# A layer norm moved between three engines: VectorE makes x1 in 128-wide instructions, ScalarE normalises x, GpSimd only adds beta

### What is the reference?

```python
h = relu(layernorm(x))
aggregated = segment_sum(relu([h[src], h[dst], edge_attr] @ msg_W1 + msg_b1) @ msg_W2 + msg_b2, dst)
updated = relu([h, aggregated] @ upd_W1 + upd_b1) @ upd_W2 + upd_b2
t = h + updated
x1 = x + (t - mean(t)) * rsqrt(var(t) + 1e-5) * gamma + beta
# second round: the same shape of work on relu(layernorm(x1)), added to x1
```

### What was edited?

VectorE makes x1 from t in two passes of four 128-wide instructions: `scale` computes (t - mean) * gamma in place, `shift` multiplies by 1/sd and adds x + beta. It does so for node groups and for edge groups. The normalisation and ReLU of a node group's x goes from VectorE to ScalarE (so t is now a plain add), and x + beta of a node group goes from VectorE to GpSimd. ScalarE no longer normalises t, GpSimd no longer multiplies by gamma nor makes x1. VectorE's output add moves to the head of its step.

```diff
 # ScalarE, step
-                    norm(node_norms, b.ring(2), 1, n_that[g.ring(2)], n_t[g.ring(2)]).then_inc(N["that"], 1)
+                g = i + 1
+                if g.inside(NG):
+                    norm(node_norms, b.ring(2), 0, n_xn[g.ring(4)], n_x[g.ring(4)], ACT.Relu).then_inc(N["xn"], 1)
...
-                    norm(edge_norms, e.ring(2), 2, a_that[0], a_t[0]).then_inc(A["that"], 1)
 # VectorE, new functions
+            def scale(norms, r, stream, t):
+                for j in range(TILES):
+                    c = stream * TILES + j
+                    last = dve.scalar_tensor_tensor(out=tile(t, j), in0=tile(t, j), scalar=norms.stats[r][:, c, 1:2],
+                                                    in1=gamma_b, op0=ALU.subtract, op1=ALU.mult)
+                return last
+            def shift(norms, r, stream, dst, src, xb):
+                for j in range(TILES):
+                    c = stream * TILES + j
+                    last = dve.scalar_tensor_tensor(out=tile(dst, j), in0=tile(src, j), scalar=norms.rstd[r][:, c:c + 1],
+                                                    in1=tile(xb, j), op0=ALU.mult, op1=ALU.add)
+                return last
 # VectorE, step
+                g = i + -7      # moved here from behind the edge normalisations
+                    dve.tensor_tensor(n_out[g.ring(2)][:, :], o_ps[:, :], n_x1[g.ring(8)][:, :], ALU.add
+                                      ).then_inc(N["out"], 1)
                 b = i + 1
                     invert(node_norms, b.ring(2), N["link"], b.done).then_inc(N["norms"], 1)
-                g = i + 1
-                    norm(node_norms, b.ring(2), 0, n_xn[g.ring(4)], n_x[g.ring(4)]).then_inc(N["xn"], 1)
+                g = i + -2
+                    scale(node_norms, b.ring(2), 1, n_t[g.ring(2)]).then_inc(N["s"], 1)
...
+                if q == 0 and f.inside(EG):
+                    scale(edge_norms, e.ring(2), 2, a_t[0]).then_inc(A["s"], 1)
+                if q == 1 and f.inside(EG):
+                    dve.wait_ge(A["xb"], f.done)
+                    shift(edge_norms, e.ring(2), 2, a_new[0], a_t[0], a_xb[f.ring(2)]).then_inc(A["new"], 1)
...
-                    dve.scalar_tensor_tensor(out=n_t[g.ring(2)][:, :], in0=n_xn[g.ring(4)][:, :], scalar=0.0,
-                                             in1=d_ps[:, :], op0=ALU.max, op1=ALU.add).then_inc(N["t"], 1)
+                    dve.tensor_tensor(n_t[g.ring(2)][:, :], d_ps[:, :], n_xn[g.ring(4)][:, :], ALU.add).then_inc(N["t"], 1)
+                g = i + -2
+                    dve.wait_ge(N["xb"], g.done)
+                    shift(node_norms, b.ring(2), 1, n_x1[g.ring(8)], n_t[g.ring(2)], n_xb[g.ring(4)]).then_inc(N["x1"], 1)
...
-                    dve.tensor_tensor(tiles(n_xb[g.ring(4)]), tiles(n_x[g.ring(4)]), beta_b.unsqueeze(1).broadcast_to([P, TILES, P]),
-                                      ALU.add).then_inc(N["xb"], 1)
 # GpSimd, step
-                    over_tiles(n_scaled[s], n_that[s], gamma_b, ALU.mult).then_inc(N["scaled"], 1)
-                    pool.tensor_tensor(n_x1[g.ring(8)][:, :], n_scaled[s][:, :], n_xb[g.ring(4)][:, :], ALU.add
-                                       ).then_inc(N["x1"], 1)
+                g = i
+                    pool.wait_ge(n_x_in[g.ring(4)], ring_landed(g, 4))
+                        pool.wait_ge(N["x1"], (g + -4).done)
+                    over_tiles(n_xb[g.ring(4)], n_x[g.ring(4)], beta_b, ALU.add).then_inc(N["xb"], 1)
...
-                    over_tiles(a_scaled[0], a_that[0], gamma_b, ALU.mult).then_inc(A["scaled"], 1)
-                    pool.tensor_tensor(a_new[0][:, :], a_scaled[0][:, :], a_xb[f.ring(2)][:, :], ALU.add
-                                       ).then_inc(A["new"], 1)
```

More of the change, by code:

```diff
@@ L184, in build @@
         n_out, n_x1n = take(2), take(2)
-        n_t, n_that, n_scaled, n_xb = take(2), take(2), take(2), take(4)
+        n_t, n_xb = take(2), take(4)
         n_hT, n_uT, n_h1T, n_v0T, n_v1T = take(2), take(2), take(2), take(2), take(2)
@@ L190, in build @@
         a_mT, a_sum, a_uT = take(1), take(2), take(1)
-        a_t, a_that, a_scaled, a_new, a_same = take(1), take(1), take(1), take(1), take(1)
+        a_t, a_new, a_same = take(1), take(1), take(1)
         n_taken[0] = 0
@@ L228, in build @@
         W = sems("folded", "pe dve rows_in")
-        N = sems("n", "stats link sd norms xn hT_ps hT u_ps uT d_ps t that scaled xb x1 "
-                      "x1n h1T_ps h1T v0_ps v1_ps v0T v1T o_ps out")
+        N = sems("n", "stats link sd norms xn hT_ps hT u_ps uT d_ps t xb x1 "
+                      "s x1n h1T_ps h1T v0_ps v1_ps v0T v1T o_ps out")
         n_x_in, n_x1_stored, n_out_stored = slot_sems("n_x_in", 4), slot_sems("n_x1_stored", 8), slot_sems("n_out_stored", 2)
-        A = sems("a", "stats link sd norms xsn xdn s_ps d_ps sT dT m_ps mT sum u_ps uT o_ps xb t that scaled new")
+        A = sems("a", "stats link sd norms xsn xdn s_ps d_ps sT dT m_ps mT sum u_ps uT o_ps xb t s new")
         a_idx_in, a_xs_in, a_xd_in, a_attr_in = (slot_sems(f"a_{w}_in", 2) for w in ("idx", "xs", "xd", "attr"))
@@ L665, in root, with norm @@
                 return act.activation(norms.sd[r][:, :], norms.sumsq[r], ACT.Sqrt, bias=eps[:, :], scale=1.0 / D)
-            def norm(norms, r, stream, dst, src):
+            def norm(norms, r, stream, dst, src, then=ACT.Identity):
                 for j in range(TILES):
                     c = stream * TILES + j
-                    last = act.activation(tile(dst, j), tile(src, j), ACT.Identity,
+                    last = act.activation(tile(dst, j), tile(src, j), then,
                                           bias=norms.shift[r][:, c:c + 1], scale=norms.rstd[r][:, c:c + 1])
@@ L704, in step @@
                     act.wait_ge(N["norms"], b.done)
-                g = i + -2
+                g = i + 1
                 if g.inside(NG):
-                    if (g + -2).inside(NG):
-                        act.wait_ge(N["scaled"], (g + -2).done)
-                    norm(node_norms, b.ring(2), 1, n_that[g.ring(2)], n_t[g.ring(2)]).then_inc(N["that"], 1)
+                    norm(node_norms, b.ring(2), 0, n_xn[g.ring(4)], n_x[g.ring(4)], ACT.Relu).then_inc(N["xn"], 1)
                 g = i + -4
@@ L860, in step @@
                 q, e = i.quarter()
[L861 to L864, removed]
-                g = i + 1
-                if g.inside(NG):
-                    norm(node_norms, b.ring(2), 0, n_xn[g.ring(4)], n_x[g.ring(4)]).then_inc(N["xn"], 1)
[L868 to L875, removed]
                 g = i + -7
@@ L882, in step @@
                                       ).then_inc(N["out"], 1)
+                b = i + 1
+                if b.inside(NG + 5):
+                    dve.wait_ge(N["sd"], b.done)
+                    invert(node_norms, b.ring(2), N["link"], b.done).then_inc(N["norms"], 1)
+                g = i + -2
+                if g.inside(NG):
+                    scale(node_norms, b.ring(2), 1, n_t[g.ring(2)]).then_inc(N["s"], 1)
+                if q == 0 and e.inside(EG + 2):
+                    dve.wait_ge(A["sd"], e.done)
+                    invert(edge_norms, e.ring(2), A["link"], e.done).then_inc(A["norms"], 1)
+                f = e + -2
+                if q == 0 and f.inside(EG):
+                    scale(edge_norms, e.ring(2), 2, a_t[0]).then_inc(A["s"], 1)
+                if q == 1 and f.inside(EG):
+                    dve.wait_ge(A["s"], f.done)
+                    if (f + -1).inside(EG):
+                        dve.wait_ge(a_stored[0], ring_landed(f + -1, 1))
+                    dve.wait_ge(A["xb"], f.done)
+                    shift(edge_norms, e.ring(2), 2, a_new[0], a_t[0], a_xb[f.ring(2)]).then_inc(A["new"], 1)
+                if q == 1 and e.inside(EG):
+                    if (e + -1).inside(EG):
+                        dve.wait_ge(A["s_ps"], (e + -1).done)
+                    norm(edge_norms, e.ring(2), 0, a_xsn[0], a_xs[e.ring(2)]).then_inc(A["xsn"], 1)
+                    norm(edge_norms, e.ring(2), 1, a_xdn[e.ring(2)], a_xd[e.ring(2)]).then_inc(A["xdn"], 1)
                 g = i + -1
@@ L885, in step @@
                     dve.wait_ge(N["d_ps"], g.done)
-                    if (g + -2).inside(NG):
-                        dve.wait_ge(N["that"], (g + -2).done)
-                    dve.scalar_tensor_tensor(out=n_t[g.ring(2)][:, :], in0=n_xn[g.ring(4)][:, :], scalar=0.0,
-                                             in1=d_ps[:, :], op0=ALU.max, op1=ALU.add).then_inc(N["t"], 1)
+                    dve.tensor_tensor(n_t[g.ring(2)][:, :], d_ps[:, :], n_xn[g.ring(4)][:, :], ALU.add).then_inc(N["t"], 1)
+                g = i + -2
+                if g.inside(NG):
+                    dve.wait_ge(N["s"], g.done)
+                    if (g + -8).inside(NG):
+                        dve.wait_ge(n_x1_stored[g.ring(8)], ring_landed(g + -8, 8))
+                    dve.wait_ge(N["xb"], g.done)
```

(18 more changed lines are left out.)

### What does the profiler show before the change?

How to read it: one execution, slowest core, us unless ns; L and a number is a source line. 1 busy time by engine, 2 the same in 40 slices (tenths; PEclk the granted TensorE clock), 3 DMA queues, 4 the chain that set the end, 5 groups by cost and what they waited for, 6 DMA issues and landing times.

```text
span 2469.0 us, 42790 instructions
## 1 busy us (share of the span) xinstructions
PE 2327.2 (94%) x11377; PEld 1438.6 (58%) x11377; DVE 1965.2 (80%) x4706; ACT 1661.2 (67%) x3585; POOL 1977.0 (80%) x1772
## 2 busy tenths in 40 slices
PE   2699999999999999999999999999996999999997
PEld 1366666666666666666666666666663555555554
DVE  3899898899898898888889889889884665566553
ACT  1587787788778778878778778778874334343332
POOL 2788888888888887888888888888866888888777
PEclk8799999999999999999999999999998999999999
DMA  9344344434444443443443443444424444444442
GB/s 80 88 124 130 116 122 126 120 117 126 126 114 123 126 123 118 122 130 113 129 125 113 133 117 122 126 121 119 124 91 134 134 134 132 126 129 140 131 128 88
DMA packets 294971, 298.77 MB, mean 121 GB/s; under 512 B 122695, under 2 KB 175445, under 8 KB 294924
## 3 DMA queue, kind: packets, MB, share of 16 engines
q1 hardware_dynamic: 254972, 246.57, 34.9%
q0 software_dynamic: 37632, 50.10, 7.8%
q10 hardware_dynamic: 2320, 1.57, 0.2%
HBM read 170.07 MB, written 129.55 MB: 121 GB/s over the span
## 4 chain that ended last, share of the span: by engine, by line
PE 56%; DVE 19%; issue 9%; POOL 8%; ACT 5%; DMA 2%; SPq 1%; DVEq 0%; POOLq 0%; ACTq 0%
PE bank L508 27%; PE bank L519 17%; DVE room L811 7%; PE bank L502 6%; ACT room L671 5%; PE bank L515 3%; DVE nn_stats L797 3%; POOL room L1038 3%; DVE room L938 2%; POOL out L1045 2%; DVE nn_shift L805 1%; DVE room L881 1%; DVE room L888 1%; POOL map_rows L1121 1%; POOL room L1035 1%
## 5 line engine op out<-in xcount | busy, mean ns | idle before, releaser
L671 ACT ACTIVATE room<-room,nn_shift,nn_rstd 128x128 f32<-128x128 f32 x1568 | 622.5, 482 | 28.8 <-DVE nn_shift L805 28.8
L508 PE MATMUL bank<-room,W2as 128*128 128x512 f32 x1176 | 545.2, 593 | 1.2 <-DVE room L995 1.2
L519 PE MATMUL bank<-W2bs,room 128*128 128x128 f32 x3920 | 498.8, 280 | 3.8 <-DVE room L1016 2.3
L1035 POOL TENSOR_TENSOR room<-room,free_b 128x512 f32<-128x512 f32 x343 | 442.3, 1289 | 72.1 <-ACT room L671 66.3
L519 PEld LDWEIGHTS bank<-W2bs,room 128*128 128x128 f32 x3920 | 456.2, 192 | 51.6 <-issue 47.2
L658 ACT ACTIVATE room<-bank,b2a_full 128x512 f32<-128x512 f32 x490 | 325.0, 684 | 218.1 <-PE bank L508 217.8
L658 ACT ACTIVATE room<-bank,cols 128x512 f32<-128x512 f32 x392 | 264.0, 686 | 295.9 <-PE bank L508 231.0
L657 ACT ACTIVATE room<-bank 128x512 f32<-128x512 f32 x588 | 336.3, 590 | 159.5 <-PE bank L502 159.1
L797 DVE BATCH_NORM_STATS2 nn_stats<-room 128x6 f32<-128x256 f32 x1176 | 407.6, 413 | 5.5 <-POOL room L1061 4.9
L502 PE MATMUL bank<-ident,room 128*128 128x128 f32 x2352 | 340.0, 274 | 71.2 <-DVE room L811 71.2
L502 PEld LDWEIGHTS bank<-ident,room 128*128 128x128 f32 x2352 | 281.8, 142 | 207.2 <-issue 164.6
(11 more groups left out here) (80 smaller groups left out, 2881.5 us busy)
## 6 DMA issues: line engine op xcount, KB each, us to landing
x_scratch<-room SPq DMA_DIRECT2D x245, 256.0 KB, 2.6
room<-x SPq DMA_DIRECT2D x196, 256.0 KB, 2.6
out<-room SPq DMA_DIRECT2D x196, 256.0 KB
room<-edge_attr_T SPq DMA_DIRECT2D x98, 256.0 KB, 3.7
room<-same_scratch SPq DMA_DIRECT2D x98, 256.0 KB, 3.8
room<-x_scratch SPq DMA_DIRECT2D x49, 256.0 KB, 2.8
room<-rcount_scratch SPq DMA_DIRECT2D x49, 256.0 KB, 4.6
room<-x,srcidx POOLq DMA_INDIRECT x196
```

Source lines behind the costliest of these rows:

```text
L508: last = pe.matmul(ps[:, :], weights[:, row, h * P:(h + 1) * P], part[:, :], start=(k == 0), stop=(k == len(parts) - 1))
L519: last = pe.matmul(tile(ps, j), tile(part, j), weights[:, h, :], start=(bias is None and h == 0), stop=(last_of and (bias is None or j == ...
L671: last = act.activation(tile(dst, j), tile(src, j), ACT.Identity, bias=norms.shift[r][:, c:c + 1], scale=norms.rstd[r][:, c:c + 1])
L1035: return pool.tensor_tensor(tiles(dst), tiles(src), row.unsqueeze(1).broadcast_to([P, TILES, P]), op)
```

### How long did it take before?

| What | us |
|---|---|
| median of three runs | 2474.87 |
| profiled execution / its span | 2471.42 / 2469.0 |
| busy over the span: TensorE, VectorE, ScalarE, GpSimd | 2327.2, 1965.2, 1661.2, 1977.0 |
| 200 to 1500 us: TensorE idle for VectorE's output add | 28.8 |
| 200 to 1500 us: VectorE idle for ScalarE's node standard deviation | 121.5 |
| 200 to 1500 us: ScalarE idle for transposes by TensorE | 113.5 |

### What was predicted before the run?

TensorE was taken to bound the stretch, VectorE staying below it at about 8.5 us a step. Up to 40 us gained from the output add, some 25 us lost waiting for x: 2460 us predicted, range 2425 to 2515.

### Faster or slower?

New time over old: 1.0062, so slower.

The changed kernel takes 2490.32 us against 2474.18 us, the medians of four runs each: a ratio of 1.0062, with a 95% interval of 1.0049 to 1.0074. It is slower by 16 us, where 14 us faster was forecast; the time lies in the stated range, on the side that was given 0.34. The profiled execution took 2490.86 us, its span is 2488.8 us.

What follows compares the result with a forecast made beforehand.

Steps and rivals of the forecast that it cites:

- the side that was given 0.34: Whole kernel: chance 0.34 of being slower, against 0.52 for faster and 0.14 for within 0.2%.
- The bound: Stretch where nodes and edges run together: TensorE busy 1270 of 1300 us, so some 40 us at most can be won.
- the removed wait for the output add: TensorE's wait for VectorE's output add, 28.8 of 30 us idle, should go: up to 40 us gained.
- The price of x on ScalarE: TensorE's transposes wait for x normalised after the update ReLU: 0.1 to 0.2 us in most steps, some 25 us lost.
- I expect half the loss back: VectorE's 0.8 us per step of contention beside GpSimd halves, giving about 8.5 us a step, below TensorE's 8.94 us.
- the forecast's own sum, 8.9 us: VectorE's node step before contention relief: 8.22 - 2.2 + 2.3 + 0.6 = 8.9 us.
- the one small instruction that showed most: VectorE instruction taking 965 ns beside GpSimd's two passes, 171 ns elsewhere; taken as 0.8 us contention per step.
- start its pass when x1 is written: GpSimd's one remaining node pass becomes free to start just after x1 is written, when VectorE turns to statistics.
- The strongest way to be slower: Three-operand all-SBUF instructions wait for GpSimd, 0.33 not 0.29 us; VectorE needs 9.5 us a step, sets pace: about 2540 us.

### Why was the prediction wrong?

**The main cause.** The change removes one wait of TensorE and puts two in its place that together are larger. A wait is sized here by how much later than usual a matmul starts behind the one in front of it, over four steps, in which one edge group is done. Before, TensorE's output product started late for VectorE's output add, by 0.97 us. After, that is gone, but TensorE's transposes of x start 0.70 us late because ScalarE now makes x, and its update product 0.55 us late because VectorE, held up beside GpSimd's passes, ends its statistics late. Lost per four steps: 0.97 us before, 1.25 us after. The 0.28 us between them make some 13 of the 19.7 us by which the two profiled spans differ. The rest goes within the first 12 steps, which take 107.1 us before and 113.8 us after. With x normalised ahead of the update ReLU on ScalarE they take 110.1 us, with GpSimd's passes cut to one column (which leaves x out of x1) 109.3 us, with both 107.0 us. The whole kernel took 2468.7 us with x first, 2458.0 us with the passes cut, and 2424.0 us with both and no such wait left.

**The bound was right.** The forecast held that TensorE bounds the stretch, at 8.94 us a step. With both new waits gone a step takes 35.72 / 4 = 8.93 us.

**The gain was there.** The forecast put the removed wait for the output add at up to 40 us, from 28.8 us that the waits of TensorE showed between 200 and 1500 us, and held that no more could be won at all. By the distances between starts of matmuls the wait was 0.97 us per four steps, 47 us in all. Of these the move of the add alone gave 29 us: 2444.6 us.

**The price of x on ScalarE was under-sized.** The forecast said a wait of 0.1 to 0.2 us in most steps, some 25 us. It is 0.235 us in three steps of four, 34 us. The mechanism was the one forecast: the first four normalisations end about when TensorE wants x. Before, the transposes start 1.89 us behind the start of the output product. After, ScalarE starts 0.38 us behind that product, its fourth normalisation ends 1.63 us later (half of the eight's 3.18 us, 1.59 us, had been taken), and the transposes start 0.05 us behind that end: 2.06 us. The rest of the 0.235 us falls between the first two transposes.

**The step that failed: "I expect half the loss back: about 8.5 us, still below TensorE's 8.94 us".** VectorE was to need 8.5 us a step, as GpSimd would make one node pass in place of two, at a time when VectorE takes statistics; and a wait of TensorE for a late VectorE was put at nothing. VectorE is busy 8.87 us a step. With GpSimd's passes cut to one column, and all of VectorE's instructions kept, it is busy 7.82 us. So the work was no larger than reckoned (four 128-wide instructions take 1.13 us where nothing holds them, 0.28 us each, for 0.29 us forecast); the collisions cost 1.05 us a step, where 0.4 us was allowed. Without that step the forecast's own sum, 8.9 us, stands. The late update product then added 27 us. With the passes cut the kernel took 2458.0 us, within 2 us of the forecast 2460, but by luck: there the wait removed (47 us for 40) and the price of x (34 us for 25) were both under-sized and nearly cancel.

Where the expected half went, the traces tell. GpSimd's passes from 200 to 1500 us, the kernel before:

```profile
L1035 POOL TENSOR_TENSOR room<-room,free_b 128x512 f32<-128x512 f32 x213 | 274.1, 1287 | 39.8 <-ACT room L671 36.3
L1061 POOL TENSOR_TENSOR room<-room 128x512 f32<-128x512 f32 x142 | 194.9, 1373 | 35.4 <-POOL room L1035 34.1
...
L1094 POOL TENSOR_TENSOR room<-room 128x512 f32<-128x512 f32 x35 | 44.6, 1273 | 5.4 <-POOL room L1035 5.1
```

The kernel after:

```profile
L1049 POOL TENSOR_TENSOR room<-room,free_b 128x512 f32<-128x512 f32 x177 | 227.9, 1288 | 5.1 <-DVE room L818 2.9
```

The passes fell from 2.75 to 1.26 per step (390 in 142 steps, 177 in 141). So did the collisions: VectorE instructions over 0.2 us longer than usual for their group were 231 before and 103 after. But each lost 0.9 us before and 1.6 us after, so the loss fell only from 210 to 163 us (lengths added up, in which overlaps count twice). Why a collision lost more after the change no run here shows. And the forecast had counted 0.8 us a step, 113 us, from the one small instruction that showed most; the beta add and x's normalisation on VectorE lost the rest of the 210 us.

Timeline of the kernel after, 1112 to 1121 us:

```profile
1112.54 2.81 DVE L818 SCALAR_TENSOR_TENSOR room<-room,nn_rstd 128x128 f32<-128x128 f32 x4
...
1113.34 1.27 POOL L1049 TENSOR_TENSOR room<-room,free_b 128x512 f32<-128x512 f32 x1
...
1115.28 2.08 DVE L789 BATCH_NORM_STATS2 nn_stats<-room 128x6 f32<-128x256 f32 x6
...
1116.99 1.29 POOL L1049 TENSOR_TENSOR room<-room,free_b 128x512 f32<-128x512 f32 x1
1117.28 1.41 DVE L789 BATCH_NORM_STATS2 en_stats<-room 128x6 f32<-128x256 f32 x4
...
1119.53 1.13 DVE L811 SCALAR_TENSOR_TENSOR room<-room,nn_stats,free_b 128x128 f32<-128x128 f32 x4
```

Four three-operand instructions take 1.13 us alone and 2.81 us beside a pass. Statistics, which read one tile, take their usual 2.08 and 1.41 us beside one.

The Trainium skill says the same on its page "SBUF — State Buffer", in "Who interferes with whom": a VectorE instruction with two inputs in SBUF contends with a GpSimd instruction that reads SBUF, and one with a single input, outside the two-port modes, does not. The trace agrees, by the 2.81 against 1.13 us and the unchanged statistics. The same three-operand operation with one of its inputs in a PSUM bank was not held either: 34 of its 36 instructions overlap a pass, and their mean is 672 ns, for 668 ns with the passes cut. The kernel after, then the one with the passes cut:

```profile
L949 DVE SCALAR_TENSOR_TENSOR room<-room,bank 128x512 f32<-128x512 f32 x36 | 24.2, 672 | 0.0
L949 DVE SCALAR_TENSOR_TENSOR room<-room,bank 128x512 f32<-128x512 f32 x35 | 23.4, 668 | 0.0
```

One input alone was no guarantee, though. In the kernel before, 49 of the 568 one-input normalisations of x (TENSOR_SCALAR) took 1.2 to 1.5 us beside a pass, for some 0.35 us; whether they ran in a two-port mode no run here shows. Four of them, the kernel before:

```profile
222.93 2.06 DVE L811 TENSOR_SCALAR room<-room,nn_stats,nn_rstd 128x128 f32<-128x128 f32 x4
...
223.28 1.37 POOL L1061 TENSOR_TENSOR room<-room 128x512 f32<-128x512 f32 x1 [0.31 <-POOL room L1035]
```

**Why the passes did not all fall on the statistics.** The forecast had GpSimd start its pass when x1 is written, just when VectorE turns to statistics. Between 200 and 1500 us GpSimd waited for x1 once, 2.9 us, and 381.4 us in 35 waits for VectorE's edge normalisations, which free the tile of the next gather. Its program is in order, so its passes came in a train behind that gather, wherever VectorE then stood.

**How VectorE reached TensorE.** The forecast compared the averages: VectorE below TensorE's 8.94 us, so TensorE sets the pace. But the collisions fall unevenly on the four steps. In the step in front of that with the edge normalisations VectorE is busy 9.98 us, and 8.32 us with the passes cut (means from 300 to 1780 us). The step with the edge normalisations is hardly held, but it is busy for 8.83 us without a gap that could make this up. Its statistics end late, and ScalarE's root waits for statistics 165.6 us in the stretch; before it was 8.3 us:

```profile
ACT nn_sd L665 <- DVE nn_stats L797: 8.3, 28, 0.5
```

The ReLUs behind the root reach TensorE one step later. That cost 0.55 us per four steps, and none with GpSimd's passes cut; the way from the collision to the ReLU is read from the trace. The strongest way to be slower, VectorE at 9.5 us a step and 2540 us, named the right collision at too large a size: on the average VectorE's 8.87 us stayed below TensorE's 8.93 us.

### What carries over to other kernels?

Contention between two engines has two sides: GpSimd's passes and the collisions both fell by more than half, but VectorE's loss by less than a quarter, as each collision cost more. Reckon such a loss over every group of instructions that is held, not from the one that shows most, and step by step, since an average below the other engine's can hide a step that is late. Ask for each moved instruction whether it reads two SBUF tiles, and ask which wait gates the other engine's pass before reckoning when it runs. On a pipelined TensorE, size waits by the distance from start to start of successive matmuls, by step type; the busy share went up here while the kernel got slower.

### What did the runs show of the hardware that was not expected?

A three-operand instruction of VectorE that had begun at 1112.80 us was not done until 1114.77 us, 1.97 us for its usual 0.34, although GpSimd's pass is shown only from 1113.34 to 1114.61 us. The hold of 1.6 us is longer than the pass; it began while the record of GpSimd still shows the issue of a gather (1112.37 to 1113.32 us). It is no single case: 33 of the 560 instructions of that group from 200 to 1500 us took 2.0 us each. So by these records the cost of one collision was not bounded by the 1.28 us of the pass. The profile calls its spans on GpSimd rough, so the pass may have begun before its record does; what GpSimd held in between no run here shows.
